# First attention of a two-layer block: the value projection moves to the head of its own head group, half of the table look-ups go to GpSimd, and the softmax's division moves behind the output projection

## The chip, the cores and the metric

One core of a Trainium2 chip runs the whole kernel. The time is the device time of one execution in microseconds (us). Before the change three runs gave 848.88, 852.43 and 840.79, median 848.88.

## What is computed

Two transformer layers on 1024 tokens of width 256: in each a layer norm, an attention and a feed-forward part with their residuals. The change touches the first attention alone, and the look-ups of the first feed-forward's weights that run beside it:

```python
T, DM = 512 * 2, 256
H, HKV, HD = 16, 4, 128           # 16 query heads, 4 key/value heads of 128
q = x @ wq; k = x @ wk; v = x @ wv
scores = q @ k.T / sqrt(HD)       # causal
p = exp(scores - max(scores)); s = p.sum(-1)
out = concat((p @ v) / s) @ wo    # 16 heads
# first feed-forward: weights are stored as indices into a table of 16 numbers
w = lut[idx]                      # gate, up (688x256) and down (256x688)
```

The matmuls keep nearly all of float32's bits: each operand is held as a large part and a small part (both fp32r), and a product is three matmuls (large by large, large by small, small by large). So each tile that feeds one needs a copy to the large part (ScalarE) and a subtraction for the small part (VectorE), or both on GpSimd.

## The kernel before

The work is written by hand as one program for each engine, joined by semaphores. The first attention goes through four head groups, g = 0 to 3, each with one key/value head and four query heads. Groups 0 to 2 are a loop, the last is written out. Inside a group all engines follow one list of steps (`attention_steps`), in slots between the score tiles. The steps, by letter, with u or i a tile of 128 queries and j a tile of 128 keys:

- **S** (TensorE) scores of tile i for some heads, **M** (VectorE) their row minimum (signs are turned), **E** (ScalarE) the exponential with its row sum. The scores have two pairs of PSUM banks.
- **T** (TensorE) transposes the four heads' probabilities of a 128x128 block, 4 instructions. ScalarE copies it (`pth`), VectorE makes the small part (`ptl`). There are two PSUM banks for this. 36 blocks in a group, and 8 more entries (u, u+1) that transpose the reciprocal sums, broadcast, which ScalarE copies to `rbc`.
- **V** (TensorE) 3 matmuls of 512 columns: values by `pth`, `ptl`, added up over j in one bank. After the last j of a tile u VectorE multiplies the bank by `rbc` into `on`, and GpSimd splits `on` into `oh` and `ol`.
- **O** (TensorE) 12 matmuls that project tile u's four heads into 256 columns of the last bank; VectorE adds them to `acc`.
- **L** (VectorE) one look-up: compare 576 indices with one of 16 numbers into `hit`, and add `hit` times the table's entry to the weights `w0`. 32 in a group, 2 halves of 16.
- **P** (TensorE, ScalarE, VectorE) one of the 12 projection chunks of the next group (2 key, 8 query, 2 value), each 6 matmuls of 512 columns, or for the values 24 of 128. In the last group four of them are **W** instead: the splitting of looked-up weights.

Engines take their instructions strictly in order, so a step that waits holds up everything behind it on its engine. Below, T(7,0) is the step T for u = 7, j = 0.

Of the kernel before, what the change touches and what calls it, by code (L numbers as in the profile page):

```python
# [15 lines left out]
P = 128  # L16
# [14 lines left out]
ENTRIES = BLOCKS + TT  # L31
# [48 lines left out]
PROJECT_AT = (23, 24, 24, 25, 26, 26, 27, 28, 28, 29, 29, 29)  # L80

LOOK_UPS = "001111111111111111111111222220"
# [3 lines left out]
def attention_steps():  # L86
# [12 lines left out]
    for u in range(TT):  # L99
        entries = [*range(u), u + 1, u]  # L100
        for n, j in enumerate(entries):
            q = SCORE_NO[(u, HG - heads_at_once(u))] + 2 + n // 2
            turned[q].append(("T", u, j))
            if j <= u:
                weighed[q + 1].append(("V", u, j))
        last[min(q + 1 + O_AFTER, SLOTS - 1)].append(("O", u))
    slots = []
    entry = 0
    for n in range(SLOTS):
        slot = []  # L110
        for k in range(max(len(turned[n]), len(weighed[n]))):
# [6 lines left out]
                + (last[n] if n == SLOTS - 1 else []) + [("S", *s) for s in SCORES[n:n + 1]])  # L118
        slots.append(slot)
    assert entry == 2 * LUT  # L120
# [4 lines left out]
ENTRY_NO = {(s[1], s[2]): n for n, s in enumerate([s for s in STEPS if s[0] == "T"])}  # L125
BLOCK_NO = {(s[1], s[2]): n for n, s in enumerate([s for s in STEPS if s[0] == "V"])}
ENTRY_AT = {n: key for key, n in ENTRY_NO.items()}
FIRST_ENTRY = [ENTRY_AT[min(n for n, key in ENTRY_AT.items() if key[0] == u)] for u in range(TT)]


def is_block(key):
    return key[1] <= key[0]


def two_layers(nc, x, wqkv0, wo0, lut, idx0, w1, router, shared, wg1, wu1, wd1, pick, out):
    ctx = ExitStack()
    with ctx:
# [40 lines left out]
        rsum = keep.tile("rsum", [P, 2, HG], F32)  # L178
# [30 lines left out]
        rbc = ra.tile("rbc", [P, BANK], F32)  # L209
# [5 lines left out]
        hit = ra.tile("hit", [P, 2, PIECE // 2], BF16)  # L215

# [81 lines left out]
        tr, tr_h, tr_l, tr_r = sem("tr"), sem("tr_h"), sem("tr_l"), sem("tr_r")  # L298
        pvb, onorm, osplit = sem("pvb"), sem("onorm"), sem("osplit")
        yp, ya = sem("yp"), sem("ya")  # L300
        s_out = sem("s_out")
        s_lut, s_idx, s_idxb, s_piece = sem("s_lut"), sem("s_idx"), sem("s_idxb"), sem("s_piece")
        w0_h, w0_l = sem("w0_h"), sem("w0_l")
# [24 lines left out]
        PJ = 12  # L328
        CHUNKS = [("k", 0), ("k", 1)] + [("q", h, c) for c in range(2) for h in range(HG)] + [("v", 0), ("v", 1)]

        def steps(more):


            kept = [st for st in STEPS if more or st[0] != "P" or st[1] in (0, 2, 4, 6)]
            return [("W", st[1] // 2) if st[0] == "P" and not more else st for st in kept]

# [138 lines left out]
        def _(sp):  # L475
# [15 lines left out]
            sp.wait_ge(ya, G * TT)  # L491
# [42 lines left out]
        def _(pool):  # L534
# [23 lines left out]
            def split_wo(g):  # L558
                pool.wait_ge(s_wo, 16 * g + 16)
                if g > 0:  # L560
                    pool.wait_ge(yp, TT * g)
# [4 lines left out]
            def unit_split(g, u):  # L566
                n = g * TT + u
                pool.wait_ge(onorm, n + 1)
                if u >= 2:
                    pool.wait_ge(yp, n - 1)  # L570
# [3 lines left out]

            def group(g, last):
                split_wo(g)
                for u in range(TT):
                    if u == 5 and not last:
                        split_qkv(g + 1)
                    unit_split(g, u)  # L580

            split_qkv(0)
# [4 lines left out]
            pool.wait_ge(ya, G * TT)  # L587
# [48 lines left out]
        def _(act):  # L636
# [19 lines left out]
            def projected(g, c):  # L656
# [3 lines left out]
                src = ps[:, c % 4, :]  # L660
# [15 lines left out]
            def group(g, more):  # L676
                for st in steps(more):
                    if st[0] == "P":
                        projected(g + 1, st[1])
                    elif st[0] == "W":  # L680

                        act.wait_ge(ex, G * len(SCORES))
                        large_weights(st[1])
                    elif st[0] == "E":
                        _, i, h0 = st
                        act.wait_ge(nm, g * len(SCORES) + SCORE_NO[(i, h0)] + 1)
                        if i >= 2:

                            act.wait_ge(tr, g * ENTRIES + ENTRY_NO[(i - 2, i - 2)] + 1)
# [6 lines left out]
                    elif st[0] == "T":  # L696
                        key = st[1:]
                        m = ENTRY_NO[key]
                        act.wait_ge(tr, g * ENTRIES + m + 1)
                        src = ps[:, T_BANK + m % 2, :]  # L700
                        if is_block(key):
                            b = BLOCK_NO[key]

                            if b >= PT_RING:
                                act.wait_ge(pvb, g * BLOCKS + b - PT_RING + 1)
                            act.activation(pth[:, b % PT_RING, :], src, ACT.Copy).then_inc(tr_h, 1)  # L706
                        else:
                            u = key[0]
                            if u >= 1:
                                act.wait_ge(onorm, g * TT + u)  # L710
                            act.activation(rbc[:], src, ACT.Copy).then_inc(tr_r, 1)

            for c in range(PJ):
# [5 lines left out]
            act.wait_ge(s_piece, G * 4 * LUT)  # L719
# [109 lines left out]
        def _(dve):  # L829
# [44 lines left out]
            def look_up(g, n):  # L874

                j, half = n // 2, n % 2
                piece = w0[:, bass.ds(g * PIECE + half * (PIECE // 2), PIECE // 2)]

                def compare(n):
                    cols = slice(n % 2 * (PIECE // 2), (n % 2 + 1) * (PIECE // 2))  # L880
                    dve.tensor_scalar(hit[:, n % 2, :], idxb[:, cols], float(n // 2), None,  # L881
                                      ALU.is_equal).then_inc(s_piece, 1)

                if n == 0:
                    dve.wait_ge(s_idx, (g + 1) * 16)
# [755 lines left out]
```

## Time and profile before

| | |
|---|---|
| median of three runs | 848.88 us (840.79 to 852.43) |
| the profiled execution | 843.75 us, its span 841.9 us |
| mean granted TensorE clock | 0.976 of full speed |
| one group of heads (the second: 168.25 to 288.95) | 120.70 us |
| busy: TensorE, VectorE, ScalarE, GpSimd | 88%, 72%, 48%, 18% of the span |

A busy share is that of an engine over the whole span; what ends a stretch is read from the stretch itself. The matmuls overlap in the pipeline, so the time that a run of them costs is read from window to window of the timeline (start to start) and not from their durations. L numbers are lines of the kernel; on this page a line can be that of a helper (all plain matmuls have one line), so tiles name the step.

### The profile page before, as it was taken

To read this page: it belongs to the slowest core of one execution; us is meant where nothing else is said; L and a number is where in the kernel's file an instruction comes from. 1 tells how busy PE (TensorE), PEld (TensorE's weight loads), DVE (VectorE), ACT (ScalarE), POOL (GpSimd) and SP (SyncE) were. 2 spreads that over 40 slices of the span, in tenths; PEclk is the share of its full clock that TensorE was granted. 3 is DMA by queue.
4 is the path that set the end of the run, shared out by engine and by line. 5 is a ranking of instruction groups with operands and counts; after the bars stand their busy time and mean duration, and the time that the engine had idled before them with its cause. 6 is when DMAs were issued, how large, how long until landed. Compare 5 with 4: busy or idle time off the path is not lost.

```text
span 841.9 us, 12834 instructions
## 1 busy us (share of the span) xinstructions
PE 739.3 (88%) x4560; PEld 535.9 (64%) x4564; DVE 608.7 (72%) x1103; ACT 400.6 (48%) x820; POOL 154.8 (18%) x114
## 2 busy tenths in 40 slices
PE   0979989979999989899899986996997889999997
PEld 0768767858777868678778765885763444343334
DVE  6439898758898678988588987566457777686703
ACT  0335454345454354453355553262544336756684
POOL 6003231122411222311231212415310000000000
PEclk9979999989999989999999999999999999999999
DMA  5000010010010010000000000700693000000001
GB/s 181 23 28 1 1 39 1 1 54 0 1 37 0 14 41 0 0 0 0 1 1 1 1 0 6 197 1 1 140 237 74 1 1 2 2 1 2 2 2 51
DMA packets 10725, 24.12 MB, mean 29 GB/s; under 512 B 1784, under 2 KB 3832, under 8 KB 10544
## 3 DMA queue, kind: packets, MB, share of 16 engines
q1 hardware_dynamic: 10208, 21.09, 9.2%
q0 software_dynamic: 464, 2.38, 1.5%
q8 instruction: 26, 0.43, 0.2%
q14 instruction: 27, 0.22, 0.1%
HBM read 21.56 MB, written 4.19 MB: 31 GB/s over the span
## 4 chain that ended last, share of the span: by engine, by line
PE 62%; DVE 20%; ACT 8%; issue 8%; DMA 1%; SPq 1%; DVEq 0%; ACTq 0%
PE ps L1183 54%; PE ps L1297 6%; DVE low L1060 4%; DVE ptl L942 3%; DVE nmin L929 3%; ACT pt L813 2%; ACT prob L692 2%; DVE w L890 2%; ACT pth L706 2%; DVE hit L881 2%; DVE xn L856 1%; DVE w0l L917 1%; DVE on L951 1%; ACT xact L791 1%; PE ps L1198 1%
## 5 line engine op out<-in xcount | busy, mean ns | idle before, releaser
L692 ACT ACTIVATE prob<-ps,nmin 128x128 f32<-128x128 f32 (+7 forms) x128 | 94.1, 741 | 90.0 <-DVE nmin L929 88.9
L942 DVE TENSOR_TENSOR ptl<-ps,pth 128x512 fp32r<-128x512 f32 x144 | 98.2, 682 | 38.6 <-ACT pth L706 37.4
L890 DVE SCALAR_TENSOR_TENSOR w<-hit,lut_sb,w 128x576 bf16 (+1 forms) x128 | 115.8, 904 | 1.2 <-DVE hit L881 0.5
L706 ACT ACTIVATE pth<-ps 128x512 fp32r<-128x512 f32 x144 | 84.8, 596 | 66.3 <-PE ps L1297 66.3
L1060 DVE TENSOR_REDUCE low<-ps 128x1 f32<-128x512 f32 (+3 forms) x192 | 94.7, 551 | 24.8 <-PE ps L1183 24.4
L813 ACT ACTIVATE pt<-ps 128x512 f32<-128x512 f32 (+3 forms) x192 | 85.6, 495 | 54.3 <-PE ps L1183 53.1
L929 DVE TENSOR_REDUCE nmin<-ps 128x1 f32<-128x640 f32 (+6 forms) x88 | 89.9, 1024 | 23.5 <-PE ps L1183 18.1
L571 POOL CAST oh<-on 128x512 fp32r<-128x512 f32 x32 | 36.9, 1152 | 371.7 <-DVE on L951 371.7
L1297 PE MATMUL ps<-ident,prob 128*128 128x128 f32 x576 | 90.0, 283 | 16.7 <-DVE ptl L942 13.7
L1297 PEld LDWEIGHTS ps<-ident,prob 128*128 128x128 f32 x576 | 66.7, 144 | 35.2 <-DVE ptl L942 22.8
L1183 PE MATMUL ps<-pth,vh 128*128 128x512 f32 x144 | 69.8, 485 | 7.2 <-DVE ptl L942 7.1
L1183 PE MATMUL ps<-ks,qs 96*128 96x512 bf16 (+3 forms) x192 | 58.1, 330 | 7.4 <-DVE low L1060 5.9
L1183 PE MATMUL ps<-kh,qh 128*128 128x512 f32 (+3 forms) x192 | 62.9, 382 | 1.4 <-DVE vl L905 1.4
L1183 PE MATMUL ps<-qs,ks 99*128 99x512 bf16 (+3 forms) x192 | 58.6, 330 | 3.7 <-DMA qs<-rows 1.5
L1183 PE MATMUL ps<-kl,qh 128*128 128x512 f32 (+3 forms) x192 | 58.3, 358 | 0.0
L1183 PE MATMUL ps<-kh,ql 128*128 128x512 f32 (+3 forms) x192 | 58.2, 357 | 0.0
L1183 PE MATMUL ps<-maskb,identb 128*128 128x128 bf16 x256 | 58.0, 230 | 0.0
L1183 PE MATMUL ps<-ptl,vh 128*128 128x512 f32 x144 | 57.2, 397 | 0.0
L1183 PE MATMUL ps<-pth,vl 128*128 128x512 f32 x144 | 57.2, 397 | 0.0
L881 DVE TENSOR_SCALAR hit<-idxb 128x576 bf16<-128x576 bf16 x128 | 50.8, 397 | 0.1
L1183 PEld LDWEIGHTS ps<-qs,ks 99*128 99x128 bf16 x192 | 18.0, 97 | 46.8 <-ACT pt L813 33.0
L573 POOL TENSOR_TENSOR ol<-on,oh 128x512 fp32r<-128x512 f32 x32 | 41.0, 1282 | 2.6
(220 smaller groups left out, 1619.1 us busy)
## 6 DMA issues: line engine op xcount, KB each, us to landing
wq_st<-wqkv SPq DMA_DIRECT2D x4, 768.0 KB, 4.4
qs<-scratch SPq DMA_DIRECT2D x24, 128.0 KB, 8.4
ks<-scratch SPq DMA_DIRECT2D x24, 128.0 KB, 9.0
idx_st<-idx SPq DMA_DIRECT2D x4, 576.0 KB, 3.7
wo_st<-wo SPq DMA_DIRECT2D x4, 512.0 KB, 3.2
acc<-x SPq DMA_DIRECT2D x8, 128.0 KB, 2.4
w_st<-w SPq DMA_DIRECT2D x1, 1024.0 KB, 12.2
out<-acc SPq DMA_DIRECT2D x4, 256.0 KB, 2.2
```

The source lines that it names most:

```text
L571: pool.tensor_copy(oh[:, u % 2, :], on[:]).then_inc(osplit, 1)
L573: pool.tensor_tensor(ol[:, u % 2, :], on[:], f32(oh[:, u % 2, :]), ALU.subtract).then_inc(osplit, 1)
L692: ins = act.activation(prob[:, i % 2, h, 0:causal_width(i)], unit_scores(i, h0)[:, k, :], ACT.Exp, scale=-1.0, bias=nmin[:, i % 2, h:h + 1 ...
L706: act.activation(pth[:, b % PT_RING, :], src, ACT.Copy).then_inc(tr_h, 1)
L813: act.activation(pt1[:, n % PT1_RING, 0:q1 - q0], ps[:, n % AHEAD, 0:q1 - q0], ACT.Exp, scale=-1.0).then_inc(b_e, 1)
L881: dve.tensor_scalar(hit[:, n % 2, :], idxb[:, cols], float(n // 2), None, ALU.is_equal).then_inc(s_piece, 1)
L890: dve.scalar_tensor_tensor(out=piece, in0=hit[:, half, :], scalar=lut_sb[:, j:j + 1], in1=piece, op0=ALU.mult, op1=ALU.add).then_inc(s_pie ...
L929: dve.tensor_reduce(nmin[:, i % 2, h:h + n], unit_scores(i, h), AX_X, ALU.min).then_inc(nm, 1)
L942: dve.tensor_tensor(ptl[:, b % PT_RING, :], ps[:, T_BANK + m % 2, :], f32(pth[:, b % PT_RING, :]), ALU.subtract).then_inc(tr_l, 1)
L1060: dve.tensor_reduce(dst, ps[:, bank:bank + -(-width // BANK), :].rearrange("p b n -> p (b n)")[:, 0:width], AX_X, ALU.min).then_inc(a_min, 1)
L1183: return pe.matmul(out_, l, r, start=first, stop=last, skip_group_check=True, **kw)
L1297: ins = pe.transpose(o, src, ident[:])
```

## The change

1. The two value chunks of a group leave the end of the group before (and the opening, for group 0) and become steps N behind S(0), S(1) of their own group. They go to the banks of V and of O, so they wait for the last addition to `acc` of the group before.
2. GpSimd does the second half of each look-up in two instructions (a compare-and-multiply to `term_p`, an addition), 16 in a group, between its splits of `on`: none ahead of the first two, then 2, 2, 3, 1, 4, 4. VectorE keeps 16, in fewer slots.
3. The eight entries that transposed the reciprocals are gone, with `rbc`. ScalarE copies the V bank to `on` unscaled. The output projection of a tile becomes two steps of 6 matmuls, each of which leaves two heads side by side, 256 columns each; VectorE adds each head to `acc`, scaled by the head's reciprocal: four additions for a tile where there was one.

```diff
-PROJECT_AT = (23, 24, 24, 25, 26, 26, 27, 28, 28, 29, 29, 29)
-LOOK_UPS = "001111111111111111111111222220"
+PROJECT_AT = (23, 24, 24, 25, 26, 26, 27, 28, 28, 29)
+VALUES_AT = 2
+LOOK_UPS = "00" + 7 * "110" + "0101000"
+POOL_LOOK_UPS = (0, 0, 2, 2, 3, 1, 4, 4)
...
+        if n == VALUES_AT:
+            slot = slot[:1] + [("E", *scored[0]), ("N", 0), ("N", 1)] + [s for s in slot[1:] if s[0] != "E"]
...
+            def look_up(g, j):
+                cols = slice(PIECE // 2, PIECE)
+                piece = w0[:, g * PIECE + PIECE // 2:(g + 1) * PIECE]
...
+                pool.tensor_scalar(term_p[:, j % 2, :], idxb[:, cols], float(j), lut_sb[:, j:j + 1],
+                                   ALU.is_equal, ALU.mult).then_inc(s_piece_p, 1)
+                pool.wait_ge(s_piece_p, g * (2 * LUT) + 2 * j + 2)
+                pool.tensor_tensor(piece, term_p[:, j % 2, :], piece, ALU.add).then_inc(s_piece_p, 1)
...
                 for u in range(TT):
+                    for j in range(sum(POOL_LOOK_UPS[:u]), sum(POOL_LOOK_UPS[:u + 1])):
+                        look_up(g, j)
...
+                    elif st[0] == "V" and st[1] == st[2]:
+                        u = st[1]
+                        act.wait_ge(pvb, g * BLOCKS + BLOCK_NO[(u, u)] + 1)
+                        if u > 0:
+                            act.wait_ge(osplit, g * (2 * TT) + 2 * u)
+                        act.activation(on[:], ps[:, O_BANK, :], ACT.Copy).then_inc(ocopy, 1)
...
+                        _, u, pair = st
+                        dve.wait_ge(rc, g * TT + u + 1)
+                        dve.wait_ge(yp, g * YS + u * (HG // 2) + pair + 1)
+                        for k in range(2):
+                            h = 2 * pair + k
+                            if k > 0:
+                                dve.wait_ge(yb, g * YS + u * (HG // 2) + pair + 1)
+                            ins = dve.scalar_tensor_tensor(out=acc[:, u, :], in0=ps[:, Y_BANK, k * D:(k + 1) * D],
+                                                           scalar=rsum[:, u % 4, h:h + 1], in1=acc[:, u, :],
+                                                           op0=ALU.mult, op1=ALU.add)
+                            ins.then_inc(ya if k else yb, 1)
...
-            def output_projection(g, u):
+            def output_projection(g, u, pair):
+                n = u * (HG // 2) + pair
                 pe.wait_ge(osplit, 2 * (g * TT + u) + 2)
-                if u > 0:
-                    pe.wait_ge(ya, g * TT + u)
...
+                if n > 0:
+                    pe.wait_ge(ya, g * YS + n + 1)
```

**TensorE at the head of a group**, behind the scores of tile 1. Before, the transposed reciprocals of tile 0 and its block follow:

```order
L1183 MATMUL ps<-maskb,identb 128x128
L1290 ISA
L1297 MATMUL ps<-ident,rsum 128x128 [waits rc]
L1297 MATMUL ps<-ident,rsum 128x128 x3
L1288 ISA
L1297 MATMUL ps<-ident,prob 128x128 [waits ex]
L1297 MATMUL ps<-ident,prob 128x128 x3
```

Now the 48 matmuls of the value projection stand there (their first rows and their last):

```order
L1200 MATMUL ps<-maskb,identb 128x128
L1229 ISA
L1200 MATMUL ps<-wq_h,xh 128x128 [waits ya]
L1200 MATMUL ps<-wq_l,xh 128x128
L1200 MATMUL ps<-wq_h,xl 128x128
...
L1200 MATMUL ps<-wq_h,xl 128x128
L1303 ISA
L1305 MATMUL ps<-ident,prob 128x128 [waits ex]
L1305 MATMUL ps<-ident,prob 128x128 x3
```

The reciprocals' transposes are gone, and the first block's transpose stands behind the whole value projection.

**VectorE between S(3) and S(4)**. Before, from the second reduction of tile 3's scores to the reduction of tile 4's:

```order
L929 TENSOR_REDUCE nmin<-ps 128x2 [waits sc]
L889 REGISTER_ALU
L890 SCALAR_TENSOR_TENSOR w_65<-hit,lut_sb,w_65 128x576 [waits s_piece]
L881 TENSOR_SCALAR hit<-idxb 128x576
L941 REGISTER_ALU
L942 TENSOR_TENSOR ptl<-ps,pth 128x512 [waits tr_h]
L928 REGISTER_ALU
L929 TENSOR_REDUCE nmin<-ps 128x1 [waits sc]
```

Now:

```order
L905 REGISTER_ALU
L906 SCALAR_TENSOR_TENSOR w_65<-hit,lut_sb,w_65 128x576 [waits s_piece]
L896 TENSOR_SCALAR hit<-idxb 128x576
L962 REGISTER_ALU [waits rc]
L967 SCALAR_TENSOR_TENSOR acc<-ps,rsum,acc 128x256 [waits yp]
L967 SCALAR_TENSOR_TENSOR acc<-ps,rsum,acc 128x256 [waits yb]
L961 REGISTER_ALU
L962 REGISTER_ALU [waits rc]
L967 SCALAR_TENSOR_TENSOR acc<-ps,rsum,acc 128x256 [waits yp]
L967 SCALAR_TENSOR_TENSOR acc<-ps,rsum,acc 128x256 [waits yb]
L946 REGISTER_ALU
L947 TENSOR_REDUCE nmin<-ps 128x1 [waits sc]
```

Two pairs of additions (tile 0's second, tile 1's first) stand between that look-up and the reduction of S(4). TensorE has the two steps O side by side ahead of S(4) too, the second with a wait for the first's additions:

```order
L1200 MATMUL ps<-wo_h,ol 128x256
L1257 ISA
L1259 REGISTER_ALU [waits osplit]
L1200 MATMUL ps<-wo_h,oh 128x256 [waits ya]
L1200 MATMUL ps<-wo_l,oh 128x256
```

Where TensorE had 12 matmuls in a row for a tile, it now has twice 6 with VectorE's additions between them.

## Rows read from the trace of the kernel before

**Rows 1.** The page: busy time of each engine, and engines of the last chain.
```profile
PE 739.3 (88%) x4560; PEld 535.9 (64%) x4564; DVE 608.7 (72%) x1103; ACT 400.6 (48%) x820; POOL 154.8 (18%) x114
PE 62%; DVE 20%; ACT 8%; issue 8%; DMA 1%; SPq 1%; DVEq 0%; ACTq 0%
```
**Rows 2.** Windows (us): busy time and instructions by engine, clock, DMA.
```profile
core 0: us, PE busy (x) PEld busy (x) DVE busy (x) ACT busy (x) POOL busy (x), PEclk, DMA share, GB/s
...
168.25:186.73 18.48, 13.01 (x76) 10.67 (x76) 9.95 (x17) 8.33 (x28) 5.82 (x4) 0.82 0.18 62
186.73:195.19 8.46, 8.46 (x54) 6.71 (x53) 7.97 (x14) 4.61 (x14) 2.41 (x2) 1.00 0.00 0
195.19:251.18 55.99, 52.29 (x323) 42.75 (x321) 50.01 (x79) 29.45 (x58) 14.77 (x10) 1.00 0.04 14
251.18:288.95 37.77, 36.94 (x218) 30.88 (x216) 30.66 (x51) 15.31 (x27) 4.84 (x4) 1.00 0.00 0
282.07:287.38 5.31, 5.31 (x50) 5.31 (x48) 3.55 (x5) 1.20 (x2) 0.45 (x1) 1.00 0.00 0
488.93:514.11 25.18, 17.40 (x99) 12.51 (x97) 23.25 (x40) 10.39 (x18) 2.40 (x2) 1.00 0.00 1
249.76:251.18 1.42, 1.42 (x14) 1.42 (x12) 1.27 (x3) 1.42 (x3) 0.00 (x0) 1.00 0.00 0
252.99:253.78 0.79, 0.79 (x6) 0.61 (x5) 0.79 (x1) 0.43 (x1) 0.00 (x0) 1.00 0.00 0
253.78:254.14 0.36, 0.36 (x6) 0.35 (x4) 0.36 (x2) 0.21 (x2) 0.00 (x0) 1.00 0.00 0
```
**Rows 3.** Groups by line: busy us, mean ns, idle before and who ended it.
```profile
L890 DVE SCALAR_TENSOR_TENSOR w<-hit,lut_sb,w 128x576 bf16 (+1 forms) x128 | 115.8, 904 | 1.2 <-DVE hit L881 0.5
L942 DVE TENSOR_TENSOR ptl<-ps,pth 128x512 fp32r<-128x512 f32 x144 | 98.2, 682 | 38.6 <-ACT pth L706 37.4
L929 DVE TENSOR_REDUCE nmin<-ps 128x1 f32<-128x640 f32 (+6 forms) x88 | 89.9, 1024 | 23.5 <-PE ps L1183 18.1 <-issue 5.4
L881 DVE TENSOR_SCALAR hit<-idxb 128x576 bf16<-128x576 bf16 x128 | 50.8, 397 | 0.1
L951 DVE TENSOR_TENSOR on<-ps,rbc 128x512 f32<-128x512 f32 x32 | 21.9, 685 | 2.5 <-PE ps L1183 2.3
L1297 PE MATMUL ps<-ident,rsum 128*128 128x128 f32 x128 | 21.1, 290 | 16.3 <-DVE rsum L938 14.8 <-DVE ptl L942 1.5
L711 ACT ACTIVATE rbc<-ps 128x512 f32<-128x512 f32 x32 | 19.1, 596 | 30.9 <-PE ps L1297 30.6
L955 DVE TENSOR_TENSOR acc<-ps,acc 128x256 f32<-128x256 f32 x32 | 13.3, 415 | 5.6 <-PE ps L1183 5.6
L573 POOL TENSOR_TENSOR ol<-on,oh 128x512 fp32r<-128x512 f32 x32 | 41.0, 1282 | 2.6
L571 POOL CAST oh<-on 128x512 fp32r<-128x512 f32 x32 | 36.9, 1152 | 371.7 <-DVE on L951 371.7
L554 POOL CAST wq_h<-wq_st 128x1536 fp32r<-128x1536 f32 x4 | 5.9, 1470 | 4.7 <-DMA wq_st<-wqkv 4.7
```
**Rows 4.** Timeline, VectorE and GpSimd: start us, us, engine, line, operation.
```profile
171.43 1.86 DVE L929 TENSOR_REDUCE nmin<-ps 128x4 f32<-128x512 f32 x2 [2.66 <-issue]
...
199.02 0.81 DVE L890 SCALAR_TENSOR_TENSOR w<-hit,lut_sb,w 128x576 bf16 x1
199.17 1.13 POOL L571 CAST oh<-on 128x512 fp32r<-128x512 f32 x1 [5.61 <-DVE on L951]
199.75 0.72 DVE L881 TENSOR_SCALAR hit<-idxb 128x576 bf16<-128x576 bf16 x1
...
227.56 3.48 POOL L556 TENSOR_TENSOR wq_l<-wq_st,wq_h 128x1536 fp32r<-128x1536 f32 x1
228.12 3.54 DVE L890 SCALAR_TENSOR_TENSOR w<-hit,lut_sb,w 128x576 bf16 x1
...
504.77 0.30 DVE L881 TENSOR_SCALAR hit<-idxb 128x576 bf16<-128x576 bf16 x1
```

More of the change, by code:

```diff
@@ L30 @@
 BLOCKS = TT * (TT + 1) // 2
-ENTRIES = BLOCKS + TT
 INTER0 = 688
@@ L99, in attention_steps @@
     for u in range(TT):
-        entries = [*range(u), u + 1, u]
-        for n, j in enumerate(entries):
-            q = SCORE_NO[(u, HG - heads_at_once(u))] + 2 + n // 2
+        for j in range(u + 1):
+            q = SCORE_NO[(u, HG - heads_at_once(u))] + 2 + j // 2
             turned[q].append(("T", u, j))
-            if j <= u:
-                weighed[q + 1].append(("V", u, j))
-        last[min(q + 1 + O_AFTER, SLOTS - 1)].append(("O", u))
+            weighed[q + 1].append(("V", u, j))
+        for pair in range(HG // 2):
+            last[min(q + 1 + O_AFTER + pair, SLOTS - 1)].append(("O", u, pair))
     slots = []
@@ L177, in two_layers @@
         ssum = keep.tile("ssum", [P, 2, HG], F32)
-        rsum = keep.tile("rsum", [P, 2, HG], F32)
+        rsum = keep.tile("rsum", [P, 4, HG], F32)
         looked = Region(keep.at)
@@ L696, in group @@
                     elif st[0] == "T":
[L697 to L713, printed above, removed]
+                        b = BLOCK_NO[st[1:]]
+                        act.wait_ge(tr, g * BLOCKS + b + 1)
+                        if b >= PT_RING:
+                            act.wait_ge(pvb, g * BLOCKS + b - PT_RING + 1)
+                        act.activation(pth[:, b % PT_RING, :], ps[:, T_BANK + b % 2, :], ACT.Copy).then_inc(tr_h, 1)
+                    elif st[0] == "V" and st[1] == st[2]:
[4 more added lines that the diff above has]
+                        act.activation(on[:], ps[:, O_BANK, :], ACT.Copy).then_inc(ocopy, 1)
+            for c in range(PQK):
                 projected(0, c)
@@ L872, in _, with look_up, compare @@
             dve.wait_ge(s_pool, 6)
[L874 to L881, printed above, removed]
+            def look_up(g, j):
+                piece = w0[:, bass.ds(g * PIECE, PIECE // 2)]
+                def compare(j):
+                    dve.tensor_scalar(hit[:, j % 2, :], idxb[:, 0:PIECE // 2], float(j), None,
                                       ALU.is_equal).then_inc(s_piece, 1)
-                if n == 0:
+                if j == 0:
                     dve.wait_ge(s_idx, (g + 1) * 16)
+                    dve.wait_ge(s_piece_p, g * (2 * LUT) + 1)
                     dve.tensor_copy(idxb[:], idx_st[:]).then_inc(s_idxb, 1)
@@ L957, in _ @@
+            dve.memset(nmin[:], 0.0).then_inc(ya, 1)
+            dve.wait_ge(ya, 1)
             dve.wait_ge(s_lut, 16)
-            for c in range(PJ):
+            for c in range(PQK):
                 projected(0, c)
@@ L1310, in group @@
                     elif st[0] == "O" and (more or st[1] < TT - 1):
-                        output_projection(g, st[1])
+                        output_projection(g, st[1], st[2])
             pe.wait_ge(s_xtl, KT * HALVES)
-            for c in range(PJ):
+            for c in range(PQK):
                 project(0, c)
```

141 lines of the change are left out of this document (66 added, 75 removed).

## The prediction

> **What bounds the kernel now.** The page first: TensorE is busy for 88% of the span and VectorE for 72%, and the chain that ended last runs through TensorE for 62% and VectorE for 20% [rows 1]. The change touches one stage, so I read that stage by windows, for the second group, which stands for all [rows 2]. It falls into four stretches. At the head (168.25 to 186.73, 18.48 us) TensorE is busy for 13.01 only: the first softmax has to come round. From there to the first scores of tile 4 (8.46) TensorE has no gap. In the middle (195.19 to 251.18, 55.99) TensorE is busy for 52.29 and VectorE for 50.01: two engines that feed each other in strict order, both nearly full, so that relief of one alone brings little. At the end (251.18 to 288.95, 37.77) TensorE is busy for 36.94 and VectorE has 7 us of room. The end of the last group is another matter (488.93 to 514.11): VectorE is busy for 23.25 of 25.18, TensorE for 17.40.
>
> **Value projection.** Its 48 matmuls take 5.31 us at the end of a group [rows 2], where TensorE ends everything. They go away there three times and once in the opening: 5.3 each. At the head the gap is 18.48 - 13.01 = 5.5 us, about their size. What takes their place: S(0), S(1) end some 3.8 us in, the reductions at 173.29 (171.43 + 1.86) [rows 4], the value matmuls at 177.4, then T(0,0) (0.36 [rows 2]) and S(2). On VectorE the two value splits (0.69 each, as for any 512 columns, [rows 3]) and the small part of T(0,0) are then done at 179.5. The look-up behind it, with its cast of the indices, takes some 2.2, and the reduction of S(2) ends at 182.6. ScalarE does that exponential before it copies `on` of tile 0 (about 184.4), and V(1,0) waits for it. I get S(3) at 186.4, against 186.73: the gap takes the projection in, and that is all.
>
> **Two steps O where one was, up to S(4).** VectorE's queue from the end of S(3) (188.3), at its prices [rows 3] less the 0.08 by which neighbours overlap (a look-up that starts at 199.02 and takes 0.81 has its successor at 199.75 [rows 4]): reduction 1.1, small part 0.6, a wait of 1.3 for ScalarE (the exponential of tile 3 stands ahead of the copy of T(2,1)), small part 0.6, look-up 1.0, a pair of additions 0.9, reduction 1.1, small part 0.6, look-up 1.0 and 0.9 more for collisions (below), a pair 0.9: 10.0, so 198.3. TensorE has reached the second of the adjacent steps O by 194.6 and waits there for that pair, 3.7 us: the new wait, with S(4) queued behind it. Six matmuls (half of 1.42 [rows 2]) later, at 199.1, S(4) starts, against 195.19. **The head costs 3.9 us**, four times.
>
> **Look-ups.** One costs VectorE 0.904 + 0.397 = 1.30 on average [rows 3], but 0.81 + 0.30 when GpSimd is still [rows 4]. The difference is collisions: `hit` took 0.72 beside GpSimd's cast, and a `w` step of 0.81 took 3.54 because GpSimd's 3.48 us subtraction had begun 0.56 earlier [rows 4]. The two exclude each other for whole instructions. So 16 look-ups off VectorE are nominally 20.8 us a group, but GpSimd, now busy for 27.8 us of a group (its four stretches [rows 2]), is then busy for some 62 at the prices below, and for 70 with what VectorE makes it wait. GpSimd's addition is its subtraction of 512 columns scaled to 576: 1.28 x 576 / 512 = 1.44 [rows 3]. Its compare-and-multiply is not in the trace. Bounds: 0.55 from the cast of 1536 (1.470 x 576 / 1536), 1.44 if it went like the subtraction; I take 0.7, near the cast, since it too has one tensor to read, and keep both ends. The GPSIMD Engine Reference of the Trainium skill (Performance versus the Vector engine) gives about 1.8 cycles of 1.2 GHz for an element at best in a longer loop, which would be 0.86 us here, an estimate. A look-up of VectorE that meets a run of them waits half an instruction for `w` and most of one for `hit`: 1.0 to 1.2 us. About 10 of 14 before S(7)'s end meet one: **0.95 on average where the rows have 0.19 now**. The bounds of this price are 0.19 (they miss each other) and 1.6 (1.44 for the compare, every one met).
>
> **The middle.** VectorE's 50.01 loses 5 look-ups (6.5) and 4 products `on` (2.7), gains 9 pairs of additions at 0.9 (8.1) for 4 single ones (1.7), and 10 look-ups pay 0.76 more (7.6): 54.8. TensorE loses six transposes of reciprocals, 2.2. VectorE now ends this stretch; with a third of the former 6.0 us of idle kept for the hand-overs it is 56.6, against 55.99: **+0.6**, four times. The copy to `on` costs ScalarE what `rbc` did (0.6, [rows 3]) and is hidden in its half-empty time.
>
> **The ends.** Groups 0 to 2: -5.3 for the values, -0.4 for a reciprocal entry. At the last step O TensorE now waits for the first pair of additions, behind VectorE's last query split (+1.6), and T(7,0) comes later, since VectorE brings its backlog along (+0.7): **-3.4**, three times. Last group: VectorE does 8 look-ups fewer (10.4) but TensorE's own work, about 14.5 with waits, comes up from below, T(7,0) is late as above, and the last large part that the feed-forward waits for now stands behind the copy of `on` on ScalarE (+2.3): -3.1, and +0.5 for a second addition ahead of the first hidden tile: **-2.6**. GpSimd's splits of `on` have 3 us and more of slack before the O that needs them, and the runs of look-ups (about 2.2 each, 4 in a row at most) fit between two of them, so they cover their own delay; DMA queues see nothing new.
>
> **Sum**: -5.3 (opening) + 4 x 3.9 + 4 x 0.6 - 3 x 3.4 - 2.6 = -0.1. On the profiled execution's 843.75 that is 843.7. This execution lies 5 us under the median of the runs shown (848.88) and inside their spread, so I put the time at 845 and forecast **no change**, with 830 to 860 as this case's own range (collisions at 0.5 or 1.4 move each group by 3 to 4 us).
>
> **Rivals.**
> - *VectorE is relieved after all: faster.* The collisions stay at about 0.3. Then VectorE does not fall behind, the wait at the adjacent steps O shrinks to a pair of additions (+1.0 a head), the middle follows TensorE (-2.2), the ends keep 0.7 more, the last end 2: -5.3 + 4.0 - 8.8 - 12.3 - 4.6 = -27, **817**. For it: the half-speed clock at the head (0.82 on average [rows 2]) came with gaps that the values now fill; and GpSimd's runs may fall where VectorE looks nothing up. Against: its look-ups lie in the same slots.
> - *The shared access makes VectorE the bound: slower.* Place: the middle of each group. If the compare-and-multiply takes 1.44, GpSimd is busy for 12 us a group more, a met look-up pays 1.6, and with 16 of them 10 us a group go to VectorE, of which I see half come through: +5.2 a group, 4 x 5.2 = +21, **865**. It decides from +4.2 a group, a collision price of about 1.5. For it: the row of 3.54. Perfetto Trace Analysis of the Trainium skill (Optimizing Scalar/DVE Operations) says that moving work between these two "might not help", since they share a read port; by that rule the time is this rival's, and the row of 3.54 agrees with the port.
> - *The values are no gain*: that the head does not swallow them. It costs 5.3 a group at most, but VectorE is late there anyway; this only widens the forecast's range upwards.
>
> **How the numbers follow.** Forecast 0.42, faster rival 0.33, slower rival 0.25. About 2% (17 us) is what a measurement of this kernel tells from no change: under 828 is faster, over 862 slower. Faster by over 2%: most of the first rival, 0.30. Slower: most of the second, with a little of the forecast's tail, 0.25. Same: 0.45. The range has to reach into both: 812 to 868.
>
> **What would show it.** Right: 48 value matmuls at the head with hardly a gap and S(3) at the same distance from S(0); a TensorE wait of 3 to 4 us on `acc` ahead of S(4); `hit` and `w` together at 1.9 or more with VectorE still at 50 us and more between S(4) and S(7); groups of 119 to 123 us, but a first group that starts 5 us earlier. Wrong: a group under 117 (the collisions were dear only on paper) or over 126 (the compare is slow). The one row to read first is GpSimd's compare-and-multiply; the next is the mean of VectorE's `w`.

## The result: slower by 3%, against a forecast of no change

The changed kernel took 870.93 us (median of four runs, 867.12 to 878.80) against 847.71 for the kernel before on the same chip: the ratio is 1.031, 95% interval 1.024 to 1.037. I had put it at 845, with 868 as the upper end. The profiled execution is the slowest of the four: it took 878.8, its span is 877.0 and the mean granted TensorE clock 0.94 (0.976 before). The tables of stretches and of waits compare such single executions, whose spans differ by 35.1 us, and not the medians.

The page of the changed kernel, busy time and engines of the chain of waits, against [rows 1]:

```profile
PE 752.7 (86%) x4432; PEld 546.7 (62%) x4436; DVE 575.1 (66%) x1040; ACT 399.2 (46%) x820; POOL 387.4 (44%) x243
PE 49%; DVE 23%; issue 9%; ACT 9%; POOL 8%; SPq 0%; DMA 0%; DVEq 0%; ACTq 0%; POOLq 0%
```

VectorE lost work as intended (608.7 to 575.1). TensorE has 128 matmuls fewer and is busy for 13 us *more*: matmuls that run at the lower clock last longer. VectorE's busy time does not hold the loss. GpSimd's more than doubled, and what that costs is read from the waits below and from the experiments.

To find the place I cut both executions at the same steps, as the prediction did: the head of a group (first scores to the first of tile 4), its middle (to the last scores), its end (to the next group), then the first feed-forward up to the second layer's first projection. Starts are read from the timeline.

| us, sum over the groups | before | changed | difference | predicted |
|---|---|---|---|---|
| opening | 48.0 | 41.2 | -6.7 | -5.3 |
| four heads | 104.8 | 148.4 | +43.6 | +15.6 |
| four middles | 222.9 | 225.3 | +2.5 | +2.4 |
| four ends | 138.5 | 127.0 | -11.5 | -13.3 |
| first feed-forward | 60.0 | 66.9 | +6.9 | +0.5 |
| rest | 267.9 | 268.1 | +0.2 | 0 |

The heads carry the miss. The stretches of the second group, in windows of the changed kernel (columns as in [rows 2]; head, middle, end):

```profile
166.18:200.75 34.57, 27.83 (x171) 22.96 (x170) 20.09 (x33) 14.11 (x42) 15.03 (x10) 0.86 0.09 32
200.75:256.85 56.10, 52.12 (x304) 42.40 (x304) 47.64 (x75) 26.93 (x53) 43.17 (x26) 0.96 0.04 14
256.85:292.49 35.64, 31.89 (x163) 26.18 (x162) 21.70 (x36) 16.23 (x27) 27.12 (x17) 0.95 0.00 0
```

In the head of 34.57 us TensorE is idle for 6.7 and runs at 0.86 of its clock. Who made it wait, TensorE's waits between 45 and 500 us, first of the kernel before, then of the changed one (us in total, times, longest):

```profile
PE ps L1297 <- DVE rsum L938: 14.8, 8, 2.2
PE ps L1297 <- DVE ptl L942: 13.1, 26, 1.2
PE ps L1183 <- DVE ptl L942: 5.1, 14, 0.6
PE ps L1297 <- ACT prob L692: 2.9, 6, 0.9
```

```profile
PE ps L1200 <- DVE acc L967: 24.2, 13, 3.4
PE ps L1305 <- ACT prob L712: 9.7, 10, 2.1
PE ps L1200 <- ACT on L727: 7.6, 4, 2.1
PE ps L1305 <- DVE ptl L957: 4.9, 12, 0.5
```

The wait for reciprocals (`rsum`, 14.8) is gone; a wait for the scaled additions (`acc`, 24.2) and one for ScalarE's copy (`on`, 7.6) took its place. The new waits stand where the prediction put them. TensorE in the changed kernel, at its two neighbouring steps O ahead of S(4) (timeline: start, us, engine, line, operation, idle before):

```profile
194.99 0.39 PE L1200 MATMUL ps<-wo_h,oh 128*128 128x256 f32 x1 [1.30 <-DVE acc L967]
...
195.56 0.28 PE L1200 MATMUL ps<-wo_l,oh 128*128 128x256 f32 x1
195.68 0.28 PE L1200 MATMUL ps<-wo_h,ol 128*128 128x256 f32 x1
199.30 0.58 PE L1200 MATMUL ps<-wo_h,oh 128*128 128x256 f32 x1 [3.34 <-DVE acc L967]
...
200.32 0.41 PE L1200 MATMUL ps<-wo_l,oh 128*128 128x256 f32 x1
200.54 0.41 PE L1200 MATMUL ps<-wo_h,ol 128*128 128x256 f32 x1
200.75 0.73 PE L1200 MATMUL ps<-kh,qh 128*128 128x512 f32 x2
```

and VectorE in the same microseconds:

```profile
191.94 0.69 DVE L957 TENSOR_TENSOR ptl<-ps,pth 128x512 fp32r<-128x512 f32 x1 [1.34 <-ACT pth L721]
192.55 1.25 DVE L906 SCALAR_TENSOR_TENSOR w<-hit,lut_sb,w 128x576 bf16 x1
193.72 0.30 DVE L896 TENSOR_SCALAR hit<-idxb 128x576 bf16<-128x576 bf16 x1
193.94 0.99 DVE L967 SCALAR_TENSOR_TENSOR acc<-ps,rsum,acc 128x256 f32<-128x256 f32 x2
194.85 1.21 DVE L947 TENSOR_REDUCE nmin<-ps 128x2 f32<-128x1024 f32 x1
195.98 0.68 DVE L957 TENSOR_TENSOR ptl<-ps,pth 128x512 fp32r<-128x512 f32 x1
196.58 1.53 DVE L906 SCALAR_TENSOR_TENSOR w<-hit,lut_sb,w 128x576 bf16 x1
198.04 0.30 DVE L896 TENSOR_SCALAR hit<-idxb 128x576 bf16<-128x576 bf16 x1
198.25 0.99 DVE L967 SCALAR_TENSOR_TENSOR acc<-ps,rsum,acc 128x256 f32<-128x256 f32 x2
```

VectorE reaches each pair of additions only through a look-up that stands ahead of it, and TensorE stands still behind both pairs. The predicted wait was 3.7; it is 3.34, and the first O, for which I had none, waits 1.30. The matmuls that follow are 0.22 us apart (200.32, 200.54) where those of the first step are 0.12 apart (195.56, 195.68): TensorE has dropped from its 2.4 to its 1.2 GHz level.

That accounts for most of the loss. The waits that this view lists add up to 37.3 us before and 51.8 after, +14.5. TensorE was at half speed for 41 us of the span before and for 106 after (worked out from the granted clock). What such a microsecond costs can be read from the rest of the kernel, which no edit touches. There the executions of different kernels differ in little but the clock; the kernel before, then "half of the additions" (an experiment below):

```profile
574.05:841.90 267.85, 232.99 (x1592) 119.81 (x1596) 166.76 (x379) 141.43 (x292) 22.69 (x8) 0.98 0.18 41
568.80:845.00 276.20, 241.74 (x1592) 122.25 (x1596) 167.24 (x379) 141.67 (x292) 22.70 (x8) 0.94 0.18 39
```

The same 1592 matmuls take 8.3 us longer with 24 us more at half speed, about a third of it; where TensorE has no gap it can be nearly half (9.40 against 16.61 us, below). So the 65 us more are worth some 22 to 30, an estimate from these two prices. The transposes of reciprocals, 32 entries of 0.36 [rows 2], save 11.5. 14.5 + 22 to 30 - 11.5 is 25 to 33, and the spans differ by 35.1. The waits behind 500 us, in the last end and the first feed-forward, are not in it.

The four executions of the changed kernel show the clock too: 867.12 and 867.48 us at 0.953 and 0.951, 874.38 and 878.80 at 0.941 and 0.940. The kernel before took 851.57 in its execution at the lowest clock, 0.955. So at about the same clock some 15 us of difference remain: part of the loss does not go with the clock.

### The profile page after: what moved, and what is told of

It reads as the page before. It is cut to its first block, busy times and chain, and to the rows that moved or that the text cites. A ratio compares the mean times of both kernels' runs of the same rounds, so it can differ in the third digit from the quotient of the medians.

```text
span 877.0 us, 12591 instructions
## 1 busy us (share of the span) xinstructions
PE 752.7 (86%) x4432; PEld 546.7 (62%) x4436; DVE 575.1 (66%) x1040; ACT 399.2 (46%) x820; POOL 387.4 (44%) x243
## 4 chain that ended last, share of the span: by engine, by line
PE 49%; DVE 23%; issue 9%; ACT 9%; POOL 8%; SPq 0%; DMA 0%; DVEq 0%; ACTq 0%; POOLq 0%
PE ps L1200 45%; DVE nmin L947 5%; POOL term_p L584 4%; DVE low L1077 4%; DVE w L906 3%; PE ps L1305 3%; DVE acc L967 2%; POOL w L587 2%; ACT pt L830 2%; ACT prob L712 2%; ACT pth L721 2%; DVE ptl L957 2%; DVE hit L896 2%; POOL ol L575 1%; DVE xn L873 1%
## 5 line engine op out<-in xcount | busy, mean ns | idle before, releaser
L584 POOL TENSOR_SCALAR term_p<-idxb,lut_sb 128x576 f32<-128x576 bf16 x64 | 154.3, 2410 | 4.7
L587 POOL TENSOR_TENSOR w<-term_p,w 128x576 f32<-128x576 f32 x64 | 92.7, 1449 | 5.3
L573 POOL CAST oh<-on 128x512 fp32r<-128x512 f32 x32 | 21.1, 659 | 164.9 <-ACT on L727 164.9
L967 DVE SCALAR_TENSOR_TENSOR acc<-ps,rsum,acc 128x256 f32<-128x256 f32 x128 | 61.5, 480 | 27.6 <-PE ps L1200 25.0
L906 DVE SCALAR_TENSOR_TENSOR w<-hit,lut_sb,w 128x576 bf16 (+1 forms) x64 | 67.6, 1057 | 0.5 <-DVE hit L896 0.2
L1200 PE MATMUL ps<-wo_h,oh 128*128 128x256 f32 x128 | 40.5, 316 | 31.4 <-DVE acc L967 24.2
L1200 PE MATMUL ps<-kh,qh 128*128 128x512 f32 (+3 forms) x192 | 65.4, 396 | 1.4 <-DVE ql L926 1.4
L648 POOL COPY vg<-xn 128x512 f32<-128x512 f32 x4 | 2.4, 613 | 145.4 <-PE ps L1200 145.3
L1200 PE MATMUL ps<-kl,qh 128*128 128x512 f32 (+3 forms) x192 | 61.2, 374 | 0.0
L1200 PE MATMUL ps<-kh,ql 128*128 128x512 f32 (+3 forms) x192 | 60.9, 372 | 0.0
```

What stands on the lines that cost most here:

```text
L584: pool.tensor_scalar(term_p[:, j % 2, :], idxb[:, cols], float(j), lut_sb[:, j:j + 1], ALU.is_equal, ALU.mult).then_inc(s_piece_p, 1)
L587: pool.tensor_tensor(piece, term_p[:, j % 2, :], piece, ALU.add).then_inc(s_piece_p, 1)
L906: dve.scalar_tensor_tensor(out=piece, in0=hit[:, j % 2, :], scalar=lut_sb[:, j:j + 1], in1=piece, op0=ALU.mult, op1=ALU.add).then_inc(s_pi ...
L967: ins = dve.scalar_tensor_tensor(out=acc[:, u, :], in0=ps[:, Y_BANK, k * D:(k + 1) * D], scalar=rsum[:, u % 4, h:h + 1], in1=acc[:, u, :], ...
L1200: return pe.matmul(out_, l, r, start=first, stop=last, skip_group_check=True, **kw)
```

## The experiments

The theories that the expectations name: **H**, the hand-over between the steps O and VectorE's scaled additions; **G**, GpSimd's look-ups; **V**, the head doesn't take the values in; **C**, the half-speed clock alone; **O**, ScalarE's copy of `on`.

### The three parts, each alone and each left out

The first edit is the kernel before with the value projection at the head, the second with GpSimd's look-ups, the third with the division behind the output projection (of each only the first or the telling lines; dots stand for the rest, which the change above has):

```diff
-PROJECT_AT = (23, 24, 24, 25, 26, 26, 27, 28, 28, 29, 29, 29)
+PROJECT_AT = (23, 24, 24, 25, 26, 26, 27, 28, 28, 29)
+VALUES_AT = 2
...
```

> Of the three parts only the value projection at the head. Theory H (the loss is the hand-over between the two steps O and VectorE's scaled additions) and theory G (it is GpSimd's look-ups) both expect this part to be a gain: 5 us in the opening, 5 at each of three group ends, given back in the head only as far as its 5.5 us of gap do not take it in: 828 to 842, heads (first score to first score of tile 4) of 27 to 29 us. Theory V (the head cannot take the values in) expects heads of 31 us and more, and 845 to 860.

```diff
-LOOK_UPS = "001111111111111111111111222220"
+LOOK_UPS = "00" + 7 * "110" + "0101000"
+POOL_LOOK_UPS = (0, 0, 2, 2, 3, 1, 4, 4)
...
```

> Of the three parts only GpSimd's half of the look-ups. Theory G expects this one to carry most of the loss: 855 to 870, with a late split of the last tile ahead of the feed-forward (its start some 5 us and more behind the last V). Theory H expects VectorE's relief to win a little, 835 to 848, apart from that late split; collisions of w and hit as in the changed kernel, 1.06 and 0.41 on average.

```diff
-                        dve.tensor_tensor(acc[:, u, :], ps[:, Y_BANK, 0:D], acc[:, u, :], ALU.add).then_inc(ya, 1)
+                            ins = dve.scalar_tensor_tensor(out=acc[:, u, :], in0=ps[:, Y_BANK, k * D:(k + 1) * D],
+                                                           scalar=rsum[:, u % 4, h:h + 1], in1=acc[:, u, :],
+                                                           op0=ALU.mult, op1=ALU.add)
...
```

> Of the three parts only the scaling behind the output projection, with all 32 look-ups on VectorE. Theory H expects the loss here: heads longer by 4 to 8 us each, 858 to 880, since VectorE has 8 us a group more to do and TensorE waits for its additions ahead of the second of two adjacent steps O. Theory G expects 840 to 855: TensorE's transposes of the reciprocals are gone and nothing collides.

The other three are the changed kernel with one of these edits taken back: the look-ups, the values, the scaling.

> The changed kernel with all 32 look-ups back on VectorE. Theory G expects 835 to 850, the loss gone. Theory H expects at least what the changed kernel shows, 868 to 890, since VectorE is even fuller. Theory C (the loss is the half-speed clock alone, brought on by TensorE's waits) expects the time to follow the granted clock: 845 to 850 if the mean clock is 0.97 again, 870 if it is 0.94.

> The changed kernel with the value projection back at the end of the group before. If the values at the head are a gain of their own (theories H and G), this is slower than the changed kernel's 871 by 5 to 20: 876 to 890. Theory V (they push the first softmax blocks back and bring on the slow clock) expects 845 to 865 and heads of 27 to 30 us.

> The changed kernel with the scaling as before: reciprocals transposed, one product on, one step O of 12 matmuls and one addition. Theory H expects the loss gone and the gain of the values left: 828 to 845, heads of 27 to 29 us. Theory G expects 855 to 872.

| kernel | median us | ratio to before, 95% | heads | middles | ends | feed-forward | rest |
|---|---|---|---|---|---|---|---|
| before | 843 to 848 | 1 | 104.8 | 222.9 | 138.5 | 60.0 | 267.9 |
| values alone | 838.22 | 0.995 (0.991 to 0.998) | 113.4 | 222.6 | 126.6 | 61.9 | 267.6 |
| GpSimd alone | 850.24 | 1.008 (1.004 to 1.011) | 104.9 | 224.8 | 138.5 | 60.0 | 273.0 |
| scaling alone | 873.43 | 1.034 (1.028 to 1.041) | 111.4 | 229.0 | 150.4 | 61.7 | 272.9 |
| values and scaling | 882.77 | 1.049 (1.042 to 1.055) | 137.0 | 230.3 | 138.5 | 61.9 | 273.0 |
| GpSimd and scaling | 869.04 | 1.030 (1.025 to 1.035) | 116.9 | 222.9 | 140.7 | 67.6 | 275.9 |
| values and GpSimd | 833.70 | 0.987 (0.981 to 0.993) | 114.9 | 222.8 | 120.0 | 62.2 | 273.1 |
| all three | 870.93 | 1.031 (1.024 to 1.037) | 148.4 | 225.3 | 127.0 | 66.9 | 268.1 |

The stretches are those of one profiled execution each. The scaling is the loss: alone it costs what the whole change costs, and without it the other two gain 1.3%, the fastest kernel with the reference's full computation here. The look-ups on GpSimd give nothing alone (+0.8%), and what they lose there does not lie in the stretches that they touch: between the profiled executions the span grew by 4.0 us and the rest alone by 5.1, at a granted clock of 0.949 against 0.981. They take 12 us off values and scaling; what they take off the values (4.5) or off the scaling (4.4) is within the intervals. With the scaling present the values save nothing: 869.04 without them against 870.93, and they cost 9 where the look-ups are VectorE's (873.43 to 882.77). Theory V holds for 2.2 us a group: the heads of "values alone" are 8.7 us longer in sum, against 20.3 that the opening (48.0 to 39.6) and the ends give back. What the heads cost together is more than the sum: 8.7 and 6.6 apart, 32.2 for values and scaling.

Four expectations missed. Theory H wanted the heads of "scaling alone" longer by 4 to 8 us each; they are longer by 1.7, and the ends (+11.9) and middles (+6.1) carry the loss. "GpSimd and scaling" lies in neither range (876 to 890, 845 to 865), and "GpSimd alone" in neither as well. Theory C wanted 870 for "values and scaling" at a clock of 0.94; at that clock it took 882, so the clock alone does not set the time.

### The scaling part, taken apart

Scaling alone, but the output projection as one step of 12 matmuls into 256 columns and one plain addition. The division by the row sums is left out of this kernel, so its time is a bound, not an alternative:

```diff
-        for pair in range(HG // 2):
-            last[min(q + 1 + O_AFTER + pair, SLOTS - 1)].append(("O", u, pair))
+        last[min(q + 1 + O_AFTER, SLOTS - 1)].append(("O", u, 0))
...
+                        dve.tensor_tensor(acc[:, u, :], ps[:, Y_BANK, 0:D], acc[:, u, :], ALU.add).then_inc(ya, 1)
...
```

> The scaling part alone, but with one step O of 12 matmuls and one plain addition a tile; the division by the row sums is left out altogether. What remains of the part is that the reciprocals' transposes are gone and ScalarE copies on in VectorE's place. Theory H (the paired steps and their four additions are the loss) expects a gain on the kernel before: 820 to 838, heads of 23 to 26 us. Theory O (the copy of on stands behind exponentials on ScalarE and holds up the next tile's V) expects 850 to 870.

Scaling alone, with the first head's addition of each pair left out (half of the heads never reach `acc`; the expectation says the second head's, which changes nothing in the count); the two steps O and their order stay:

```diff
-                        for k in range(2):
+                        for k in (1,):
...
```

> The scaling part alone (run s_only, 873) with the second head's addition of each pair left out: 64 additions instead of 128, two steps O a tile and their waits kept. If VectorE's time is the loss, half of s_only's 30 us and more goes with the 16 x 0.45 us a group: 845 to 858. If the loss is the hand-over itself (a bank that TensorE may not touch until VectorE has reached it), 862 to 872.

| | median us | ratio, 95% | the second group: head, middle, end |
|---|---|---|---|
| before | 844 | 1 | 26.9, 56.0, 37.8 |
| plain addition, no division | 807.11 | 0.954 (0.946 to 0.963) | 22.0, 52.2, 36.5 |
| half of the additions | 840.87 | 0.994 (0.990 to 0.998) | 26.3, 55.7, 38.1 |
| scaling alone | 873.43 | 1.034 (1.028 to 1.041) | 28.6, 57.4, 40.1 |

The stretches are again of one execution each; that of "half of the additions" took 846.77, 6 us over its median. Taking the reciprocals' transposes and the products off the path was worth 37 us, far more than I gave it. [rows 3] had it: 16.3 us of idle stand ahead of the `ident,rsum` transposes, and [rows 2] puts an entry at 0.36, so 32 of them are 11.5 more. The paired steps with four additions then cost 66 (873.43 - 807.11), about half of which (33) goes with half of the additions. Both kernels came out below every range that their expectations give, and the second does not part the two theories of its expectation: about half of the charge goes with the first additions, and the other half stays with the paired steps and their second ones. The grouped line of TensorE's first output-projection matmul shows the same in its idle time, "half of the additions" first, then "scaling alone":

```profile
L1179 PE MATMUL ps<-wo_h,oh 128*128 128x256 f32 x128 | 39.5, 309 | 13.1 <-DVE acc L946 13.0
```

```profile
L1181 PE MATMUL ps<-wo_h,oh 128*128 128x256 f32 x128 | 41.1, 321 | 21.6 <-DVE acc L948 21.3
```

In the plain kernel this idle time is 0.0.

### Neighbouring steps O

The changed kernel, with the two steps O of tile 0 one slot earlier, so that no two steps O stand side by side ahead of S(4):

```diff
-            last[min(q + 1 + O_AFTER + pair, SLOTS - 1)].append(("O", u, pair))
+            last[min(q + 1 + O_AFTER + pair - (u == 0), SLOTS - 1)].append(("O", u, pair))
```

> The changed kernel with tile 0's two steps O one slot earlier each, so that no two steps O stand side by side inside a group. Theory H in its narrow form (the wait of 3.3 us at the adjacent pair) expects heads shorter by 3 to 4 us each and 850 to 860. If VectorE's backlog is what counts and not the place, the wait moves to the next O: 866 to 874. Theory G expects no change.

And besides, tile 7's first step O ahead of the last projection chunk, so that there are no neighbours at the end of a group either:

```diff
+        if n == SLOTS - 1:
+            first = slot.index(("O", TT - 1, 0))
+            slot.insert(slot.index(("P", 9)), slot.pop(first))
```

> The changed kernel with tile 0's steps O one slot earlier and the first O of tile 7 ahead of the last projection chunk, so that no two steps O are neighbours. Theory H expects the wait of 1.7 us at each group's end to go as well, ends of 32 to 33.5 us against 34, and 848 to 856. Theory C (the slow clock at the heads comes from the waits at a group's end) expects besides that no stretch of 17 us at half speed is left.

They took 858.10 us (ratio 1.020, 1.014 to 1.026), in the expected range, and 842.82 (0.998, 0.994 to 1.002), below it. Two changes of place, with every instruction kept, take back the whole 3%. TensorE's waits for `acc` between 45 and 500 us went from 24.2 over 10.2 to 5.2 (the first of these two from an execution of 848.54 us, the fastest of its four):

```profile
PE ps L1200 <- DVE acc L967: 10.2, 8, 1.8
```

```profile
PE ps L1308 <- ACT prob L715: 15.1, 16, 2.2
...
PE ps L1203 <- DVE acc L970: 5.2, 8, 1.3
```

The time fell by 28 us (870.93 to 842.82), between the two profiled executions by 37 (878.80 to 841.46). These waits fell by 19.0, but waits for the exponentials and the splits took part of that back: all that the view lists went from 51.8 to 43.5, by 8. The larger part goes with the clock. Windows at the value projection (first scores to S(2)) of the changed kernel, the second and the third group:

```profile
166.18:177.00 10.82, 10.82 (x87) 10.55 (x85) 3.58 (x5) 4.12 (x18) 3.40 (x2) 0.84 0.13 48
292.49:309.10 16.61, 16.61 (x86) 16.23 (x85) 3.57 (x5) 4.51 (x18) 3.41 (x2) 0.53 0.09 32
```

and the third group's of the kernel without neighbours:

```profile
277.40:286.80 9.40, 9.35 (x85) 9.18 (x85) 3.48 (x5) 4.68 (x19) 3.37 (x2) 1.00 0.16 56
```

The same 85 matmuls without a gap take 9.40 us at the full clock and 16.61 at a granted 0.53, which is mostly the 1.2 GHz level. In sum the changed kernel's TensorE was at half speed for 106 us of its span, the kernel before for 41, these two for 55 and 51, "values and GpSimd" for 55. From 106 to 51 is 18 to 25 us of time at the prices above, which with the 8 of waits is 26 to 33 of the 37. As theory C expected, no long stretch at half speed is left at a head of the kernel without neighbours, where the first of the two still has one (16.6 us up to S(2) of its second group); these are single executions.

### GpSimd's look-ups

GpSimd alone, its compare without the second operation (it leaves out the table's entry), one execution:

```diff
-                pool.tensor_scalar(term_p[:, j % 2, :], idxb[:, cols], float(j), lut_sb[:, j:j + 1],
-                                   ALU.is_equal, ALU.mult).then_inc(s_piece_p, 1)
+                pool.tensor_scalar(term_p[:, j % 2, :], idxb[:, cols], float(j), None,
+                                   ALU.is_equal).then_inc(s_piece_p, 1)
```

> GpSimd's look-ups alone (run g_only), its compare without the multiplication by the table's entry (one operation, so the weights are wrong). If the second operation or the table's scalar makes the 2.4 us, it falls to 1.2 us or less; if it is the instruction or the bf16 input, it stays above 2.0.

First that kernel's row, then that of GpSimd alone:

```profile
L585 POOL TENSOR_SCALAR term_p<-idxb 128x576 f32<-128x576 bf16 x64 | 108.4, 1694 | 4.0
```

```profile
L585 POOL TENSOR_SCALAR term_p<-idxb,lut_sb 128x576 f32<-128x576 bf16 x64 | 156.2, 2441 | 4.7
```

The second operation costs 0.75 us of 2.44, and 1.69 without it is still above my upper bound of 1.44. The expectation had 1.2 or less, or 2.0 and more, and neither came. The time, 854.18 in the one run, did not fall with the 48 us that GpSimd saved, so nothing shows that this kernel waited for the compare. The shorter compare even cost VectorE more: its `hit` went from 374 to 775 ns on average and its `w` from 1096 to 870, as more of the `hit` met GpSimd's additions.

What remained open was the first feed-forward, +6.9 us. Two kernels, the changed one and values with GpSimd, with the same look-ups spread differently:

```diff
-POOL_LOOK_UPS = (0, 0, 2, 2, 3, 1, 4, 4)
+POOL_LOOK_UPS = (0, 2, 3, 3, 3, 3, 2, 0)
```

> The changed kernel with GpSimd's look-ups spread as 0, 2, 3, 3, 3, 3, 2, 0 over the query tiles in place of 0, 0, 2, 2, 3, 1, 4, 4, so that none stands ahead of the last split. In the changed kernel the feed-forward's start to the second layer's projection took 66.9 us against 59.9 before, and the ends 127.0. Theory G (GpSimd's last look-ups make the split of tile 7 and the last weights late): that stretch goes back to 60 to 62, the sum to 871 - 5 to -7 = about 865, and the head stays as it is. Rival (the stretch is long because of the two steps O of the last tile and their hand-over to VectorE, as with the scaling part): it stays at 66 to 67 and the time at 868 to 874. If the earlier look-ups delay the splits of tiles 1 to 5, the middles (225.3) grow by what the ends give back.

> The values and the look-ups on GpSimd, scaling as before (833.7 with the old spread), with the look-ups spread as 0, 2, 3, 3, 3, 3, 2, 0. Theory G: the first feed-forward stretch (62.2) and the last end (22.7) lose 1 to 3 us together, so 831 to 833. Rival (more look-ups in the middle collide with VectorE's fuller stretch): the middles (222.8) grow by 1 to 2 a group, so 836 to 841.

They took 892.21 us (ratio 1.056, 1.049 to 1.062) and 862.69 (1.020, 1.015 to 1.026): the spread of sixteen look-ups moves this kernel by 21 and 29 us. In the changed kernel the forecast on the disputed stretch held: the first feed-forward fell from 66.9 to 61.8 as theory G says, by 5.0; the other 1.9 stand in "values alone" and "scaling alone" as well. In the changed kernel GpSimd looks up until 547.8, and the last split behind that holds TensorE (timelines of GpSimd and TensorE):

```profile
546.47 1.39 POOL L587 TENSOR_TENSOR w<-term_p,w 128x576 f32<-128x576 f32 x1
547.82 0.61 POOL L573 CAST oh<-on 128x512 fp32r<-128x512 f32 x1
548.50 1.27 POOL L575 TENSOR_TENSOR ol<-on,oh 128x512 fp32r<-128x512 f32 x1
```

```profile
549.83 0.58 PE L1200 MATMUL ps<-wo_h,oh 128*128 128x256 f32 x1 [3.24 <-POOL ol L575]
```

Both forecasts on the total fell: the middles grew by 38 and 37 us, over 9 a group (in the changed kernel the heads gave 19 of it back, 148.4 to 129.6, and no head of it had its value projection at half speed). Three look-ups ahead of a split last 11.8 us (211.77 to 223.59). TensorE of the early spread, at the step O behind such a run (the split ended at 225.54), and its waits between 45 and 500:

```profile
225.67 0.58 PE L1200 MATMUL ps<-wo_h,oh 128*128 128x256 f32 x1 [6.74 <-POOL ol L575]
```

```profile
PE ps L1200 <- POOL ol L575: 25.1, 4, 6.7
PE ps L1200 <- DVE acc L967: 22.7, 13, 2.6
```

Its longest wait is for GpSimd's split where there were 3.8 us in sum.

## Why the prediction was wrong

- **The head, the step that failed** ("The head costs 3.9 us, four times"): measured 7.1 and 7.6 in the first two groups, 14.1 and 14.8 in the others, 43.6 in sum where 15.6 stood. The mechanism, a wait for VectorE's additions at the second of the neighbouring steps, was there: 3.34 (3.7 predicted), and without neighbours the loss is gone. Three terms were mis-sized, read from the second group and, for the third, from the other two. S(3) starts 20.1 us behind S(0), not 18.2: the values lengthen a head by 2.2 even alone, not by nothing, and the granted clock was 0.86 here. From there to S(4) it is 14.4, not 12.7: the first O waits too (1.30), and half-speed matmuls double its second run (1.45 for 0.71). And in two groups the value projection itself runs at half speed, 16.6 us up to S(2) for 9.4 to 10.8.
- **The clock has no term in the sum**. I took it for something that gaps cause and the values would cure (first rival). "Values alone" has 31 us at half speed, the kernel before 41, the changed one 106. No run changes the clock by itself, but the untouched rest prices it, so that it comes to some 22 to 30 of the 35 us between the profiled executions. Theory C is not right alone: 15 us are left at the same clock. It can't be parted from H on the cause, since the half-speed time went down with the neighbours (106, 55, 51). What decides whether a given group's values run at half speed stays open: the early spread has the same neighbours at the end of a group and starts its second group at the full clock.
- **Scaling, credited too little and charged too little**. The transposed reciprocals' waits (16.3 of idle in [rows 3]) were not in the sum; the plain kernel shows the removal to be worth 37 us. The charge of the pairs is 66 where mine came to 15.6 in the heads and 8.1 - 1.7 of VectorE time in each middle. Both missed, in opposite directions. That the middles came out at about the predicted +2.4 is luck and confirms neither. VectorE was busy for 47.64 us of the second middle, not 54.8, and did not bound it (nor does the sum there come out: 54.8 and a third of 6.0 are 56.8, so +0.8 and not +0.6 a group).
- **GpSimd's compare-and-multiply**: 2.41 on average, beyond both bounds (0.55 and 1.44) and three times the 0.7 taken. Cast and subtraction were the wrong neighbours. The addition came out as scaled, 1.45 (1.44). By the GPSIMD Engine Reference of the Trainium skill (Performance versus the Vector engine) the compare would have been 0.86, an estimate; the trace does not agree.
- **The collision price**: 0.36 a look-up (1.057 + 0.413 against 0.81 + 0.30), not 0.95. A look-up met by the slow compare pays almost nothing (last section), so the long compare did not become the slower rival: its condition (1.44 or more for the compare) came true, its mechanism did not. Its 865 lies near the result, for another reason. The second group's 126.3 us pass the mark of 126 that was to mean a slow compare, and that sign misleads in the same way. The look-ups alone bring no gain (+0.8%) though VectorE's busy time fell from 608.7 to 549.3.
- **The values**: opening -6.7 (predicted -5.3) and ends -11.5 (-13.3) are close. "The values are no gain" is true in the changed kernel (869.04 without them) and false alone (0.995).
- **Runs of look-ups "cover their own delay"**: not ahead of the last split, 5.0 of the 6.9 us in the first feed-forward, and with three ahead of a split in the middle they cost 38. The length of 2.2 for each was really 3.8.
- The rival on the faster side needed collisions of 0.3. They were 0.36, and without the scaling the time is 833.70. It failed on the additions, which it priced at 1.0 a head.

## What to carry to other kernels

A step that is split in two with another engine's work between can cost the queue ahead of that work on the other engine. Look at what stands in front of it there, and put other work of the waiting engine between the halves (here 28 us for two changes of place). Read the granted clock beside the waits: here the kernels with more waits of this kind were mostly those with more time at half speed (24 us in the plain kernel, 41 before, 106 with all three). When work moves to a slow engine that also feeds the critical one, count its runs ahead of each thing it feeds: sixteen look-ups spread differently moved these kernels by 21 and 29 us. Judge the removal of a small step by the idle time in front of it, not only by its own length.

## What was not expected of the hardware

GpSimd's comparison of 576 indices took 2.21 to 2.23 us in 23 of the 24 cases in which no look-up of VectorE met it, while its cast of 512 values took 0.61 (547.82). In the changed kernel it lasted 2.72 on average in the 22 cases in which a `hit` of VectorE ran wholly inside it, and 2.22 in the 8 in which only a `w` did. VectorE's instruction kept its time: 0.30 in all 22, and 0.81 in 11 of the 12 cases of a `w` inside (1.28 in the other):

```profile
207.67 2.22 POOL L584 TENSOR_SCALAR term_p<-idxb,lut_sb 128x576 f32<-128x576 bf16 x1
```

```profile
209.02 0.81 DVE L906 SCALAR_TENSOR_TENSOR w<-hit,lut_sb,w 128x576 bf16 x1
```

The additions do lengthen it: the `w` of 192.55 took 1.25 and that of 196.58 took 1.53, both beside GpSimd's two-input additions (191.76 and 196.10). So a slow instruction can be a better neighbour than a fast one. The Trainium skill (SBUF — State Buffer, Who interferes with whom) says that a VectorE instruction with two inputs in SBUF contends with a GpSimd instruction that reads SBUF; beside the additions the trace agrees (1.25 and 1.53 for 0.81), beside the compare it does not (0.81 in 11 of 12 cases), and the measurement decides.
